# A decoder layer on one core: the second norm's scale from the first norm's variance, routing in two parts, and new instruction orders

### Which function is being tuned?

```python
x = _layernorm(x + attention(x, Wq, Wkv, Wo, bo))          # 16 heads, 4 kv heads, rotary, softmax
x = _layernorm(x + cross(ctx, x, mask, ...))               # the queries come from layernorm(x) again:
#   ln = (x - mu) * rsqrt(var + LN_EPS) * g + b;  q = ln @ Wq.T;  k, v from ln and from 77 context rows
#   rmsnorm of q and k, 4 heads, masked softmax, @ Wo.T + bo
logits = x @ gate_w.T                                       # 8 experts
w, sel = top_k(logits, 2);  w = softmax(w)
x = _layernorm(x + sum over the two chosen of w * (x @ expert_w[e].T))
```

### Which lines change?

The scale of the second norm (`z`) is computed from the variance of the first (`a`): `ve_z = var * (1 + eps) + eps * eps`, and the second norm is applied to `x_n`, the input of the first, with the first norm's mean. The step `b_ln` is gone, `b_zrs` waits for `a_st`, and the next load of `x_n` waits for `b_z` too. The routing is in two steps: `c_top` finds the two largest logits and their difference, for the exponential, and frees the gate's bank; `c_route` computes the ranks, which `c_w` then compares and multiplies in one operation each. The sequences of all five engines are new.

```diff
@@ -341,7 +342,7 @@
     return ({"a_turn": "a_lo", "a_max": "a_mx", "a_mrow": "a_neg", "a_scores": "a_exp", "a_pv": "a_div", "a_ot": "a_otlo",
              "b_zt": "b_zhi", "b_ct": "b_chi", "b_cproj": "b_cxn", "b_turn": "b_lo", "b_cturn": "b_clo2", "b_max": "b_mx",
              "b_maxc": "b_mxc", "b_mrow": "b_neg", "b_scores": "b_exp", "b_pv": "b_div", "b_ot": "b_otlo", "b_wo": "b_res",
-             "c_x2t": "c_lo", "c_gate": "c_route", "c_expert": "c_acc"}[name], b, *args)
+             "c_x2t": "c_lo", "c_gate": "c_top", "c_expert": "c_acc"}[name], b, *args)
 
 
 def build(nc, ins, out):
@@ -443,6 +444,7 @@
         gt, eq = (lay(NT, E * E).rearrange("p t (e f) -> p t e f", e=E) for _ in range(2))
         rank, sel0, sel1 = sb("rank", [P, NT, E]), sb("sel0", [P, NT, E]), sb("sel1", [P, NT, E])
         top = sb("top", [P, 6, NT])
+        by_size = sb("by_size", [P, NT, E])
         gate = sb("gate", [P, NT, E])
         gw = sb("gw", [P, KC, 2 * E], F32R)
 
@@ -545,6 +547,7 @@
             def a_ldn(b):
                 if b:
                     sp.wait_ge(done["a_norm"], nth("a_norm", b - 1))
+                    sp.wait_ge(done["b_z"], nth("b_z", b - 1))
                     sp.nop(nofuse=True)
                 sp.dma_start(x_n[:], ins["x"][b].rearrange("(t p) c -> p t c", p=P)).then_inc(done["a_ldn"], 16)
 
@@ -1026,7 +1029,7 @@
                 run(x2_hi[:], o[:, :].rearrange("p (h n) -> p h n", h=2), ACT.Copy).then_inc(done["c_hi2"], 1)
 
             def c_exp(b):
-                act.wait_ge(done["c_route"], nth("c_route", b))
+                act.wait_ge(done["c_top"], nth("c_top", b))
                 run(top[:, 3, :], top[:, 2, :], ACT.Exp).then_inc(done["c_exp"], 1)
 
             own = dict(w_high=w_high, w_gate=w_gate, a_xhi=a_xhi, a_val=a_val, a_hi=a_hi, a_neg=a_neg, a_exp=a_exp,
@@ -1095,7 +1098,7 @@
                 root("a").then_inc(done["a_rs"], 1)
 
             def b_zrs(b):
-                pool.wait_ge(done["b_ln"], nth("b_ln", b))
+                pool.wait_ge(done["a_st"], nth("a_st", b))
                 root("z").then_inc(done["b_zrs"], 1)
 
             def b_crs(b):
@@ -1167,7 +1170,7 @@
 
             def normed(n, dst, src, rows, tiles):
                 for t in range(tiles):
-                    ins_ = v.tensor_scalar(dst[t], src[t], mv[n][0:rows, t, 0:1], rs[n][0:rows, t:t + 1],
+                    ins_ = v.tensor_scalar(dst[t], src[t], mv["a" if n == "z" else n][0:rows, t, 0:1], rs[n][0:rows, t:t + 1],
                                            ALU.subtract, ALU.mult)
                 return ins_
 
@@ -1235,17 +1238,16 @@
 
             def a_st(b):
                 dve.wait_ge(done["a_res"], nth("a_res", b))
-                stats("a", tiles_of(x_n), P, NT).then_inc(done["a_st"], 1)
+                stats("a", tiles_of(x_n), P, NT)
+
+                v.tensor_scalar(ve["z"][:], mv["a"][:, :, 1], 1.0 + LN_EPS, LN_EPS * LN_EPS, ALU.mult,
+                                ALU.add).then_inc(done["a_st"], 1)
 
             def a_norm(b):
                 dve.wait_ge(done["a_rs"], nth("a_rs", b))
                 if b:
                     dve.wait_ge(done["b_bias"], nth("b_bias", b - 1))
                 normed("a", tiles_of(x1), tiles_of(x_n), P, NT).then_inc(done["a_norm"], 1)
-
-            def b_ln(b):
-                dve.wait_ge(done["a_norm"], nth("a_norm", b))
-                stats("z", tiles_of(x1), P, NT).then_inc(done["b_ln"], 1)
 
             def b_z(b):
                 if b == 0:
@@ -1255,7 +1257,7 @@
                 else:
                     dve.wait_ge(done["b_pv"], nth("b_pv", b - 1, 1))
                 dve.wait_ge(done["b_zrs"], nth("b_zrs", b))
-                normed("z", tiles_of(z), tiles_of(x1), P, NT).then_inc(done["b_z"], 1)
+                normed("z", tiles_of(z), tiles_of(x_n), P, NT).then_inc(done["b_z"], 1)
 
             def b_cln(b):
                 dve.wait_ge(done["b_ldc"], nth("b_ldc", b) * 48)
@@ -1368,31 +1370,35 @@
                 v.tensor_tensor(x2_lo[:], o[:, :].rearrange("p (h n) -> p h n", h=2), x2_hi[:],
                                 ALU.subtract).then_inc(done["c_lo"], 1)
 
-            def c_route(b):
-
+            def c_top(b):
                 o = filled("c_gate", b)
                 link(v.tensor_reduce(lg[:], o[:, 0:NT * 2 * E].rearrange("p (t s e) -> p t e s", t=NT, s=2), AX.X, ALU.add))
+                for it in range(NT):
+                    ins_ = v.max(by_size[:, it, :], lg[:, it, :])
+                link(ins_)
+                v.tensor_tensor(top[:, 2, :], by_size[:, :, 1], by_size[:, :, 0], ALU.subtract).then_inc(done["c_top"], 1)
+
+            def c_route(b):
+
+                dve.wait_ge(done["c_top"], nth("c_top", b))
                 own_l = lg[:].unsqueeze(3).to_broadcast([P, NT, E, E])
                 other = lg[:].unsqueeze(2).to_broadcast([P, NT, E, E])
+                link(v.tensor_tensor(eq[:], other, own_l, ALU.is_equal))
                 v.tensor_tensor(gt[:], other, own_l, ALU.is_gt)
-                link(v.tensor_tensor(eq[:], other, own_l, ALU.is_equal))
                 link(v.tensor_tensor(eq[:], eq[:], before[:].unsqueeze(1).to_broadcast([P, NT, E, E]), ALU.mult))
                 link(v.tensor_tensor(gt[:], gt[:], eq[:], ALU.add))
-                link(v.tensor_reduce(rank[:], gt[:], AX.X, ALU.add))
-                v.tensor_scalar(sel0[:], rank[:], 0.0, None, ALU.is_equal)
-                link(v.tensor_scalar(sel1[:], rank[:], 1.0, None, ALU.is_equal))
-                v.tensor_reduce(top[:, 0, :], lg[:], AX.X, ALU.max)
-                link(v.tensor_tensor(gate[:], lg[:], sel1[:], ALU.mult))
-                link(v.tensor_reduce(top[:, 1, :], gate[:], AX.X, ALU.add))
-                v.tensor_tensor(top[:, 2, :], top[:, 1, :], top[:, 0, :], ALU.subtract).then_inc(done["c_route"], 1)
+                v.tensor_reduce(rank[:], gt[:], AX.X, ALU.add).then_inc(done["c_route"], 1)
 
             def c_w(b):
                 dve.wait_ge(done["c_exp"], nth("c_exp", b))
                 link(v.tensor_scalar(top[:, 4, :], top[:, 3, :], 1.0, None, ALU.add))
                 link(v.reciprocal(top[:, 4, :], top[:, 4, :]))
                 link(v.tensor_tensor(top[:, 5, :], top[:, 4, :], top[:, 3, :], ALU.mult))
-                v.tensor_tensor(sel0[:], sel0[:], top[:, 4, :].unsqueeze(2).to_broadcast([P, NT, E]), ALU.mult)
-                link(v.tensor_tensor(sel1[:], sel1[:], top[:, 5, :].unsqueeze(2).to_broadcast([P, NT, E]), ALU.mult))
+                dve.wait_ge(done["c_route"], nth("c_route", b))
+                for n, t in enumerate((sel0, sel1)):
+                    ins_ = v.scalar_tensor_tensor(t[:], rank[:], float(n), top[:, 4 + n, :].unsqueeze(2).to_broadcast([P, NT, E]),
+                                                  ALU.is_equal, ALU.mult)
+                link(ins_)
                 v.tensor_tensor(gate[:], sel0[:], sel1[:], ALU.add).then_inc(done["c_w"], 1)
 
             def c_acc(b, e):
```

The sequences, first and last steps of some engines (- before, + after):

```diff
 PE, first
-0.a_proj:K/A 0.a_proj:V/B 0.a_proj:0/C 0.b_ct/D 0.a_turn:K/E 0.a_proj:1/F 0.a_proj:2/G 0.a_turn:0/A 0.a_proj:3/B 0.a_turn:1/C
+0.a_proj:K/A 0.a_proj:V/B 0.b_ct/C 0.a_proj:0/D 0.a_turn:K/E 0.a_proj:1/F 0.a_turn:0/G 0.a_proj:2/A 0.a_proj:3/B 0.a_turn:1/C
 SP, first
-0.w_load:0 0.w_load:1 0.a_ldx 0.w_load:2 0.consts 0.b_ldc 0.w_load:3 0.a_ldn 0.gains 0.w_load:4 0.w_load:5
+0.w_load:0 0.w_load:1 0.a_ldx 0.b_ldc 0.w_load:2 0.consts 0.gains 0.w_load:3 0.a_ldn 0.w_load:4 0.w_load:5
 DVE, first
-0.w_lo:0 0.w_lo:1 0.w_lo:2 0.b_cln 0.a_rope:K 0.b_cn 0.a_rope:0 0.w_lo:3 0.a_rope:1 0.a_lo:K 0.a_rope:2 0.a_rope:3 0.a_lo:0
+0.w_lo:0 0.w_lo:1 0.b_cln 0.w_lo:2 0.b_cn 0.a_rope:K 0.a_rope:0 0.w_lo:3 0.a_rope:1 0.a_lo:K 0.a_rope:2 0.a_lo:0
 PE, from the last attention output of batch 7
-7.a_ot:3/D 6.b_scores:1:0/F 6.b_scores:1:1/E 6.b_scores:1:2/B 4.c_expert:2/A 7.a_wo:3 6.b_pv:1/G 4.c_expert:3/C 6.b_ot/F 4.c_expert:4/D 4.c_expert:5/E 6.b_wo/B 7.b_ct/A 7.b_zt/G 4.c_expert:6/F 4.c_expert:7/C 7.b_cproj/D 7.b_proj:q/E
+7.a_ot:3/B 6.b_scores:1:0/C 6.b_scores:1:1/A 6.b_scores:1:2/D 4.c_expert:4/F 6.b_pv:1/G 7.b_ct/E 7.a_wo:3 6.b_ot/C 4.c_expert:5/B 7.b_cproj/A 6.b_wo/D 4.c_expert:6/F 7.b_zt/G 4.c_expert:7/E 5.c_x2t/C 7.b_cturn/B 7.b_proj:q/D
```

More of the change, by code:

```diff
@@ L69 @@
[L69 to L73, removed]
@@ new lines @@
+        0.a_scores:3:1:0/C 0.a_ot:2/B 0.a_scores:3:1:1/G 0.a_pv:3:0/F 0.b_cturn/D 0.a_pv:3:1/A 0.a_wo:2 1.a_proj:V/E
+        1.a_proj:0/C 0.a_ot:3/G 1.a_proj:1/B 1.a_proj:2/F 1.a_turn:0/A 0.a_wo:3 1.a_turn:1/D 1.a_proj:3/E
+        1.a_max:0:0/C 1.a_max:0:1/G 1.a_max:0:2/B 1.a_max:0:3/F 1.a_max:1:0/C 1.a_max:1:1/G 1.a_max:1:2/B 1.a_mrow:0/F
+        1.a_max:1:3/C 2.a_proj:K/F 1.a_scores:0:0:0/A 1.a_scores:0:0:1/G 1.a_scores:0:1:0/B 1.a_scores:0:1:1/C
+        0.b_zt/A 1.a_pv:0:0/G 1.a_turn:2/B 1.a_pv:0:1/C 1.a_mrow:1/E 0.b_proj:q/F 0.b_proj:k/A 1.a_max:2:0/G
@@ new lines @@
+        1.a_max:2:1/D 1.a_ot:0/C 1.a_scores:1:0:0/E 1.a_scores:1:0:1/B 1.a_scores:1:1:0/G 1.a_scores:1:1:1/E
```

(94 more changed lines are left out.)

358 lines of the change are left out of this document (132 added, 226 removed).

### What did one profiled run look like?

How to read it: one execution, slowest core, us unless ns; L and a number is a source line. 1 busy time by engine, 2 the same in 40 slices (tenths; PEclk the granted TensorE clock), 3 DMA queues, 4 the chain that set the end, 5 groups by cost and what they waited for, 6 DMA issues and landing times.

```text
span 659.1 us, 13382 instructions
## 1 busy us (share of the span) xinstructions
PE 630.7 (96%) x4984; PEld 604.6 (92%) x4984; DVE 527.3 (80%) x1295; ACT 343.4 (52%) x661; POOL 183.9 (28%) x176
## 2 busy tenths in 40 slices
PE   4799999999999899999999999999999999998986
...
DVE  3975887888779887698869988798788897589576
...
PEclk9899999999999998999999999999999999999699
...
GB/s 166 184 130 1 16 19 2 2 33 6 1 1 18 38 1 1 1 18 38 2 1 1 50 6 1 2 2 37 3 1 2 22 2 1 1 17 1 17 16 16
DMA packets 16511, 14.52 MB, mean 22 GB/s; under 512 B 4952, under 2 KB 14464, under 8 KB 16448
## 3 DMA queue, kind: packets, MB, share of 16 engines
...
## 4 chain that ended last, share of the span: by engine, by line
PE 85%; DVE 6%; issue 5%; POOL 1%; DMA 1%; SPq 1%; ACT 0%; POOLq 0%; DVEq 0%
PE bank_F L674 3%; PE bank_A L674 3%; PE bank_C L674 2%; PE bank_Y L697 2%; PE bank_Y L699 2%; PE bank_Y L698 2%; PE bank_G L674 2%; PE bank_B L674 2%; PE bank_D L674 2%; PE bank_G L596 2%; PE bank_G L597 2%; PE bank_G L598 2%; PE bank_E L674 2%; PE bank_E L805 2%; PE bank_A L596 2%
## 5 line engine op out<-in xcount | busy, mean ns | idle before, releaser
L1072 POOL TENSOR_TENSOR rot<-rot_c,rot_s 128x512 f32<-128x512 f32 x40 | 52.3, 1309 | 168.9 <-DVE rot_s L1193 153.0
L697 PE MATMUL bank_Y<-w_hi,att_hi 128*128 128x256 f32 x128 | 37.3, 291 | 0.0
L698 PE MATMUL bank_Y<-w_lo,att_hi 128*128 128x256 f32 x128 | 35.8, 280 | 0.0
L699 PE MATMUL bank_Y<-w_hi,att_lo 128*128 128x256 f32 x128 | 35.8, 280 | 0.0
L1116 POOL TENSOR_TENSOR ri<-ss,half_neg 128x8 f32<-128x8 f32 x16 | 26.2, 1643 | 32.0 <-DVE ss L1275 31.8
L596 PE MATMUL bank_A<-w_hi,x_hi 128*128 128x256 f32 x72 | 22.2, 308 | 8.5 <-POOL x_lo L1061 8.5
L596 PE MATMUL bank_G<-w_hi,x_hi 128*128 128x256 f32 x76 | 22.9, 301 | 1.6 <-POOL x_lo L1061 0.9
L698 PEld LDWEIGHTS bank_Y<-w_lo,att_hi 128*128 128x128 f32 x128 | 24.1, 189 | 0.2
L697 PEld LDWEIGHTS bank_Y<-w_hi,att_hi 128*128 128x128 f32 x128 | 24.1, 188 | 0.2
L699 PEld LDWEIGHTS bank_Y<-w_hi,att_lo 128*128 128x128 f32 x128 | 24.1, 189 | 0.0
L910 ACT ACTIVATE t<-bank_B 64x512 fp32r<-64x512 f32 x36 | 21.3, 591 | 5.4 <-PE bank_B L611 5.0
...
## 6 DMA issues: line engine op xcount, KB each, us to landing
...
t<-mrow SPq DMA_DIRECT2D x64, 2.0 KB
...
```

The lines of the kernel that those rows point to most:

```text
L697: mm(o, l_hi, r_hi, start=(g == 0 and it == 0 and p == 0), stop=False, skip_group_check=True)
L698: mm(o, l_hi, r_lo, start=False, stop=False, skip_group_check=True)
L699: ins_ = mm(o, l_lo, r_hi, start=False, stop=(g == HKV - 1 and p == 1), skip_group_check=True)
L1072: tt(rot[n % 2][:], rot_c[n % 2][:].rearrange("p t h d -> p (t h) d"), rot_s[n % 2][:].rearrange("p t h d -> p (t h) d"), ALU.add).then_in ...
```

### What were the times without the change?

| what | before |
|---|---|
| median of three runs | 662.8 us |
| the profiled execution's time | 660.92 us |
| its span | 659.1 us |
| TensorE matmul busy | 630.7 us (96%) |
| VectorE busy | 527.3 us (80%) |
| ScalarE busy | 343.4 us (52%) |
| GpSimd busy | 183.9 us (28%) |
| TensorE's mean granted clock | 0.982 |

### What happened to the run time?

Run time went down by 0.69%.

| what | before | after |
|---|---|---|
| median | 661.95 us (20 runs) | 656.46 us (20 runs, 654.27 to 660.03) |
| ratio of the times | | 0.9931, interval 0.9907 to 0.9956 |
| the profiled execution's time, its span | 660.92, 659.1 us | 656.41, 654.6 us |
| TensorE busy in the span | 630.7 us | 627.0 us |
| VectorE busy | 527.3 us | 513.5 us |

A forecast was written before the change was run, and what follows sets the result against it. The prediction took TensorE to bound the kernel nearly everywhere. Terms of 1 us (idle time), 1.5 us (clock dip) and 1 us (new order) made 3.5 us of 662.8, so 659.3 us, with a range from 653.5 to 665.5 us.

The forecast's parts named there:

- TensorE sets the end nearly everywhere: Whole kernel: TensorE busy all 50 us from 450 to 500 us, VectorE 40.52, so most VectorE work removed was slack.
- 10 us of VectorE are removed: Second norm's statistics, all eight batches: about 1.3 us each, 10 us of VectorE, go at the cost of one small operation.
- the routing becomes a little shorter: Routing on VectorE: a little shorter, and the exponential no longer waits for the ranks; no separate size given.
- an earlier gate brings nothing at the very end: Last accumulation, at 652.80 us: it had waited 0.56 us for TensorE, so an earlier gate only makes VectorE wait longer.
- 1 us for idle time saved between 600 and 612 us: Stretch where VectorE counts between 606 and 612 us, busy 5.62 of 6 us, TensorE 5.00: 1 us gained.
- 1.5 us for a part of the clock dip behind it: After 612 us: clock at 0.50, then 0.65, loses about 5.1 us; three chances in ten that it does not come.
- 1 us for the new order elsewhere: Rest of the kernel, outside the 600 to 612 us stretch and the clock dip: the new order gains 1 us.
- the fourth weight load comes late: Start: load issued some 6 us later behind the gains' thirteen transfers; up to 4 us lost if two query projections wait.
- the term for the order: Kernel outside the late stretch and clock dip: 1 us gained by the new order.
- the term for the last batch: Late stretch from 600 us: 1 us for idle time saved and 1.5 us for a part of the clock dip.

### Why was the prediction right, and where its terms were not?

The main cause first. The change gains 0.7% (656.5 us, ratio 0.9931), and this takes two things together: less time on VectorE, and new orders on all engines that use it. With the new computations in the old orders the kernel took 663.2 us (1.0027, no gain). With the new orders and the old computations it took 674.9 us, as GpSimd waited 7.6 us for the second norm's variance. With the changed kernel's VectorE given back the 1.2 us of statistics in each batch, used by nobody, the time was 660.0 us (1.0015) and all of the gain was gone.

One kernel's executions spread over 13 us by TensorE's mean granted clock. A line fitted through all executions, time against clock loss ((1 - mean clock) x time) with one constant for each kernel, gives an estimate of the parts. Against the kernel before as it was timed beside these runs, the changed one gains 3.7 us on average: 1.9 us (1.5 to 2.3) without clock loss, and 1.8 us (0.8 to 2.7) by a smaller clock loss. The two parts hang on different things. The statistics given back cost 4.4 us without clock loss and left the clock loss as it was (7.2 us, against 7.3), so the first part needs the shorter work, and the second goes with the new orders.

Point by point:

- The prediction said that TensorE sets the end nearly everywhere, so that most of the VectorE work removed was slack. This was right in the old orders, and the new computations alone show it: VectorE's busy time went from 527.3 to 517.6 us at no gain. In the new orders it was no longer so, since the statistics given back cost 4.4 us there.
- It said that 10 us of VectorE are removed and the routing becomes a little shorter. Right in size: in the changed kernel VectorE works 13.8 us less, and the added operation takes 0.16 us. With the old routing put back the kernel took 657.7 us, 1.6 us more without clock loss, so the routing's small part counted more than the prediction gave it.
- It said that an earlier gate brings nothing at the very end. Right in the profile: the last three accumulations each wait 0.58 us for TensorE's experts, so an earlier gate only makes VectorE wait.
- It gave 1 us for idle time saved between 600 and 612 us and 1.5 us for a part of the clock dip behind it. This step failed. In the profiles TensorE's idle time between 600 and 612 us did fall, from 2.33 to 0.96 us, but between 576 and 600 us it rose from 0.91 to 2.54: the waits of batch 7 only moved. The clock then falls as before, for the same 5.1 us. The idea behind it is borne out: with 45 idle matmuls put in front of the waiting steps of batch 7, the late fall was gone in the profiles of both kernels, and the changed kernel took 653.2 us. In the profiled pair the change did not do this. Whether it made the fall rarer is not shown: 12 of 63 executions of the kernel before had a whole loss of 2.6 us, half of this fall, so there it did not come in full.
- It gave 1 us for the new order elsewhere. This is mis-sized: what was gained lies outside the step above, 1.9 us without loss and 1.8 us of clock loss. The profiles place it only in part. Between 200 and 300 us TensorE's idle time fell from 1.77 to 0.36 us (two waits of 1.0 and 0.7 us at the scores are gone), but between 300 and 600 us it rose from 1.03 to 3.25 us, and over the whole span it is 28.4 and 27.6 us. The other 3.7 us of the 4.5 between the two spans are busy time of TensorE: the profile before has falls of the clock at 80 and 250 us, and the changed one has none between 33 and 600 us.
- It feared that the fourth weight load comes late and costs up to 4 us. The load was late (its split came 2.2 us later), but TensorE was busy 20.42 us of the first 33 us, against 20.50 before. The projections that need it had been placed later as well.

The sum came to 3.5 us; measured were 5.5 us by the medians and 4.6 us by the ratio. That they lie so close is luck: the term for the order was too small by about as much as the term for the last batch was too large. The range, 653.5 to 665.5 us, also held the time without any change. So the forecast of the place was wrong, and what was right is the direction and why the gain is small: TensorE is busy 96% of the span.

What stays open is why the old orders meet more of the early clock falls. It goes with the orders and not with VectorE's work. Among the executions within 1.5% of their kernel's fastest, 22 of 56 of the kernel before and 6 of 10 with the new computations in the old orders had a mean clock below 0.983; the changed kernel, the one with the statistics given back and the one with the old routing never had, in 44. (The new orders with all of the old computations had 0.976 to 0.986, but there TensorE had new waits of up to 6.7 us.) That the early waits are the cause isn't shown. With them filled too, the kernel before still had 0.981 to 0.994 in nine of twelve executions. And after the same 6.39 us busy between 72 and 80 us the clock fell to 0.82 in one profile of these instructions and stayed at 1.00 in another. In the Trainium skill, "TensorE: Matmul & The Clock Gate", Part 1, activity is what releases the throttle, and at a kernel's start the count of matmuls at half clock changes from one execution to the next. The late fall of this case agrees with the first (it went away when TensorE was kept busy); the fall at 176 us, after 8.00 of 8 us busy, is not explained by it. As in the second, executions of one kernel differ here, by 0.970 to 0.996 in the mean clock, though not at the start alone: the falls at 80 and 250 us lie far behind it.
